# A gated cross-attention layer on one core: the feed-forward loop, the border and the first batch reordered, two small products cut into smaller array tiles

### What is the reference?

```python
q, k, v = heads(layernorm(x), Wq, bq), heads(ctx, Wk, bk), heads(ctx, Wv, bv)
q_prime = relu(einsum('bhnd,fd->bhnf', q, Wqf))          # mapped queries
k_prime = relu(einsum('bhnd,fd->bhnf', k, Wkf)) * mask   # mapped keys, 64 features
kv = einsum('bhnf,bhne->bhfe', k_prime, v)               # key-value product, 64 x 32 per head
k_sum = sum(k_prime, axis=2)
out = (q_prime @ kv) / (q_prime @ k_sum + 1e-8)
x = x + tanh(g_xattn) * (out @ Wo.T + bo)
# feed-forward: RMS norm, int8 activations, ternary weights
h = quant(rmsnorm(layernorm(x)))
value, gate = split(h @ ternary(w_gv).T)                 # 2 x 2048 columns
u = quant(value * silu(gate))
x = x + tanh(g_ffn) * (layernorm(x) + u @ ternary(w_out).T)
```

### What does the change do?

The key-value product uses 32 array columns per product (four quarters) and one column of ones per head, so there are twice as many products with 33 moving columns each; ScalarE spreads the one denominator column over 32 when it copies the product out, in two instructions. The mapped keys use tiles of 32 rows and 64 columns, again twice as many products, and begin per chunk of the keys. In the feed-forward loop VectorE does the whole norm of tile i first, then the down product's output row, then the products of tile i-1; ScalarE takes in tile i+1 first; the last four down products come after all gate and value products, on two banks. The turn of the second context tile moves behind the mapped keys, and the loads and set-up of the first batch stand in another order.

```diff
-    VROW = HD + NH * HD + HD
+    HV = HD + 1
...
+            def out_bank(t):
+                return bank[WO if t in (NTILE - 3, NTILE - 1) else OUT]
...
                     load_key_weight(0)
-                    load_ctx(0, 0)
-                    for m in range(1, KC):
-                        load_key_weight(m)
-                    load_x(0)
-                    load_weight("v", wv_ld)
+                    for j, (t0, n) in enumerate(TT):
+                        sp.dma_start(ctx_nat[0:n, 0, j, :], ctx_dram[0, t0:t0 + n, :]).then_inc(first_ld[j], 16)
+                    load_key_weight(1)
+                    load_key_weight(2)
...
                     def kv_copy(b):
                         act.wait_ge(kv_mm, b + 1)
-                        nc.scalar.activation(kv_sb[:].rearrange("f p e -> f (p e)"), kv_bank(b)[:], ACT.Copy).then_inc(kv_ok, 1)
+                        src = kv_bank(b)[:, 0:NP * HV].rearrange("f (i w e) -> f i w e", w=2, e=HV)
+                        pairs = [[NP * 2 * HD, P], [4 * HD, NP // 2]]
+                        nc.scalar.activation(bass.AP(kv_sb, 0, pairs + [[3 * HD, 2], [1, HD]]), src[:, :, :, 0:HD], ACT.Copy)
+                        nc.scalar.activation(bass.AP(kv_sb, HD, pairs + [[HD, 2], [1, HD]]),
+                                             src[:, :, :, HD:HV].to_broadcast((P, NP // 2, 2, HD)), ACT.Copy).then_inc(kv_ok, 1)
...
+                    for i in range(3, NTILE):
                         if active(i, -1):
                             take_in(i + 1)
+                        u_bf16(i - 2, 0)
+                        u_bf16(i - 2, 1)
+                        h_bf16(i)
+                        silu(i - 1, 0)
+                        base_row(i)
+                        for j in range(1, JB):
+                            silu(i - 1, j)
...
+                    for i in range(3, NTILE):
+                        residual_norm(i)
+                        weighted(i)
+                        scales(i)
+                        rounded(i)
+                        if i < NTILE - 1:
+                            out_row(i - 3)
+                        for j in range(JB):
+                            products(i - 1, j)
+                        u_scale(i - 1)
+                    for j in range(JB):
+                        products(NTILE - 1, j)
+                    u_scale(NTILE - 1)
+                    for t in range(NTILE - 4, NTILE):
+                        out_row(t)
...
                         for p in range(NP):
                             for j, (t0, n) in enumerate(TT):
-                                for q in range(2):
+                                for quarter in range(4):
+                                    q, part = divmod(quarter, 2)
                                     h = 2 * p + q
                                     c, k = divmod(h, HPC)
-                                    last = nc.tensor.matmul(
-                                        kv_bank(b)[q * FD:(q + 1) * FD, p * 2 * HD:(p + 1) * 2 * HD].rearrange("f (a e) -> f a e", a=2),
-                                        kmap[0:n, kmap_tile(b, j), (k * KC + c) * FD:(k * KC + c + 1) * FD],
-                                        v_and_ones(j, n, h, ones_first=p % 2), start=(j == 0), stop=(j == NT - 1))
+                                    f0 = (k * KC + c) * FD + part * HD
+                                    last = nc.tensor.matmul(kv_bank(b)[quarter * HD:(quarter + 1) * HD, p * HV:(p + 1) * HV],
+                                                            kmap[0:n, kmap_tile(b, j), f0:f0 + HD], vones[0:n, j, h * HV:(h + 1) * HV],
+                                                            start=(j == 0), stop=(j == NT - 1))
...
                     def mapped_keys(g, r, tiles):
...
-                        for j in tiles:
-                            t0, n = TT[j]
-                            for c in range(KC):
-                                for k in range(HPC):
...
-                                    last = nc.tensor.matmul(dst[k][0:n, cols], kT[rows, c, t0:t0 + n], fmap_k[rows, :],
-                                                            start=True, stop=True)
+                        for c in range(KC):
+                            if tiles[0] == 0:
+                                pe.wait_ge(kt_ok, (g * GB + r) * KC + c + 1)
+                            for j in tiles:
+                                t0, n = TT[j]
+                                for s0 in range(0, n, P // 2):
+                                    sn = min(P // 2, n - s0)
+                                    for k in range(HPC):
...
+                                        last = nc.tensor.matmul(dst[k][s0:s0 + sn, cols], kT[rows, c, t0 + s0:t0 + s0 + sn], fmap_k[rows, :],
+                                                                start=True, stop=True)
...
                             if not opening:
-                                pe.wait_ge(kt_ok, (b + 1) * KC)
                                 mapped_keys(g, r, (0, 1))
                                 kv(b - 1)
-                            mapped_keys(g, r, (2,))
+                                mapped_keys(g, r, (2,))
+                                if turns:
+                                    transpose_ctx(g, mode, r + 1, 1)
...
-                    for i in range(3, NTILE + 3):
-                        if active(i, 0):
-                            project(i)
-                        if active(i, 3):
-                            t = i - 3
...
-                        if active(i, 1):
-                            gate_values(i - 1)
+                    for i in range(3, NTILE - 1):
+                        project(i)
+                        down(i - 3)
+                        gate_values(i - 1)
+                    project(NTILE - 1)
+                    gate_values(NTILE - 2)
+                    gate_values(NTILE - 1)
+                    for t in range(NTILE - 4, NTILE):
+                        down(t)
```

More of the change, by code:

```diff
@@ L194, in flamingo_gated_layer @@
             wk_ld = [sem(f"wk_ld{m}") for m in range(KC)]
+            first_ld = [sem(f"first_ld{j}") for j in range(NT)]
             ctx_ld = [sem(f"ctx_ld{i}") for i in range(2)]
@@ L375, in load_x @@
                     def load_x(g):
-                        if not (isinstance(g, int) and g == 0):
-                            sp.wait_ge(x_t, g * GB)
+                        sp.wait_ge(x_t, g * GB)
                         sp.dma_start(x_nat[0:SQ, :, :], x_dram[bass.ds(g * GB, GB)].rearrange("r p d -> p r d")
@@ L485, in _ @@
                     sp.dma_start(mask_nat, a["mask_BxS2_ff1"]).then_inc(small_ld, 16)
[L486 to L488 removed]
+                    load_weight("v", wv_ld)
+                    sp.dma_start(bias_col[:, 0, :], a["L0_xattn_bq"].rearrange("(c p) -> p c", p=P),
+                                 allow_slow_non_contiguous=True).then_inc(small_ld, 16)
+                    load_weight("q", wq_ld)
                     sp.dma_start(bv_bc[:], a["L0_xattn_bv"].partition_broadcast(P)).then_inc(bv_ld, 16)
@@ new lines, in turn_u, with store_tile @@
+                    def turn_u(t):
+                        for w in range(2):
+                            sp.wait_ge(uq_ok, t * 2 + w + 1)
+                            if w == 0 and t >= 2:
+                                sp.wait_ge(out_mm, t - 1)
+                            sp.dma_start(uT[:, t % 2, 8 * w:8 * w + 8, :], uq[:, w * HID // 2:(w + 1) * HID // 2], transpose=True
+                                         ).then_inc(uT_ld[t % 2], 16)
+                    def store_tile(t):
+                        if t:
+                            sp.wait_ge(out_st, t * 16)
+                        sp.wait_ge(o_ok, t + 1)
+                        sp.dma_start(out_rows[t * P:(t + 1) * P, :], o_sb[:, t % 2, :]).then_inc(out_st, 16)
@@ new lines, in _ @@
+                    for i in range(2, NTILE):
+                        if i == 4:
+                            store_attn(B - 1)
+                        if active(i, -2):
+                            load_tile(i + 2)
+                        turn_u(i - 2)
+                        turn_h(i)
+                        if 3 <= i < NTILE - 1:
+                            store_tile(i - 3)
+                    turn_u(NTILE - 2)
+                    store_tile(NTILE - 4)
+                    store_tile(NTILE - 3)
@@ L552, in _ @@
+                    turn_u(NTILE - 1)
+                    store_tile(NTILE - 2)
+                    store_tile(NTILE - 1)
                     sp.wait_ge(out_st, 16 * NTILE)
@@ L760, in group @@
                                     hi_x(g, mode, c)
-                                if opening and c < 2:
-                                    setup_weight("k", c + 2, c + 2)
+                                if opening and c == 0:
+                                    for m in range(2, KC):
+                                        setup_weight("k", m, m)
```

(127 more changed lines are left out.)

103 lines of the change are left out of this document (40 added, 63 removed).

### What does the profiler show before the change?

One profiled execution on the slowest core, in us unless ns is written; L12 is line 12 of the kernel. 1 busy time (PEld: TensorE's weight loads), 2 busy tenths in 40 slices (PEclk: granted clock), 3 DMA queues, 4 the chain that ended last, 5 costly groups with the idle time before them and its releaser, 6 DMA issues.

```text
span 1308.4 us, 29144 instructions
## 1 busy us (share of the span) xinstructions
PE 1246.7 (95%) x12579; PEld 976.6 (75%) x12579; DVE 754.9 (58%) x1326; ACT 541.1 (41%) x926; POOL 256.0 (20%) x239
## 2 busy tenths in 40 slices
PE   6999999999999999999999999999879999999996
PEld 6898989988989988898989899888434444444442
DVE  5255526535644653663565275356757777777774
ACT  4454444534343444234343434343424434443442
POOL 1011101101100100110111021012223443344331
PEclk9999999999999999999999999999989999999998
DMA  6335322332331223333223232524334443444333
GB/s 179 96 106 172 118 78 80 92 87 71 109 94 57 69 71 79 87 99 88 62 71 93 66 101 69 151 64 132 100 87 97 107 107 89 102 106 103 89 81 77
DMA packets 182432, 123.85 MB, mean 95 GB/s; under 512 B 123232, under 2 KB 148352, under 8 KB 182176
## 3 DMA queue, kind: packets, MB, share of 16 engines
q1 hardware_dynamic: 182304, 121.98, 34.4%
HBM read 79.87 MB, written 19.40 MB: 76 GB/s over the span
## 4 chain that ended last, share of the span: by engine, by line
PE 78%; DVE 8%; issue 7%; POOL 4%; DMA 1%; ACT 1%; SPq 0%; POOLq 0%; DVEq 0%; ACTq 0%
PE m_banks L1194 16%; PE m_banks L1195 15%; PE m_banks L1196 15%; PE bank L1291 7%; PE m_banks L1334 7%; PE bank L1486 3%; PE bank L1267 3%; PE m_banks L1448 3%; DVE um L1021 2%; PE m_banks L1421 2%; PE bank L1307 2%; DVE u L1017 2%; POOL uround L642 2%; POOL aT_lo L595 1%; PE bank L1194 1%
## 5 line engine op out<-in xcount | busy, mean ns | idle before, releaser
L1194 PE MATMUL m_banks<-ctxT_hi,wkT_hi 128*128 128x362 f32 x512 | 171.8, 336 | 3.2 <-DVE wkT_lo L876 2.7
L768 ACT ACTIVATE kT_qT<-m_banks,bias_col 128x361 f32<-128x361 f32 x128 | 72.0, 564 | 243.2 <-PE m_banks L1196 238.4
L1101 DVE SCALAR_TENSOR_TENSOR vones<-m_banks,maskT,bv_masked 128x512 f32<-128x512 f32 (+1 forms) x96 | 72.1, 751 | 168.1 <-PE m_banks L1196 168.1
L1195 PE MATMUL m_banks<-ctxT_lo,wkT_hi 128*128 128x362 f32 x512 | 168.2, 328 | 0.0
L1196 PE MATMUL m_banks<-ctxT_hi,wkT_lo 128*128 128x362 f32 x512 | 167.9, 328 | 0.0
L896 DVE TENSOR_TENSOR ctxT_lo<-bank,ctxT_hi 128x512 fp32r<-128x512 f32 (+1 forms) x95 | 62.7, 660 | 173.1 <-ACT ctxT_hi L668 172.9
L1194 PE MATMUL m_banks<-wvT_hi,ctxT_hi 128*128 128x512 f32 (+1 forms) x384 | 157.6, 410 | 0.0
L577 POOL TENSOR_TENSOR bv_masked<-bv_bc,maskT 128x1536 f32<-128x1536 f32 x32 | 89.8, 2808 | 326.4 <-DVE vones L1101 321.5
L1196 PE MATMUL m_banks<-wvT_hi,ctxT_lo 128*128 128x512 f32 (+1 forms) x384 | 151.2, 394 | 0.0
L1195 PE MATMUL m_banks<-wvT_lo,ctxT_hi 128*128 128x512 f32 (+1 forms) x384 | 151.2, 394 | 0.0
L1448 PE MATMUL m_banks<-wgvT,hT 128*128 128x512 bf16 x560 | 129.4, 382 | 4.5 <-DVE u L1017 3.2
(11 more groups left out here) (144 smaller groups left out, 2151.8 us busy)
## 6 DMA issues: line engine op xcount, KB each, us to landing
ctx_nat<-in_ctx SPq DMA_DIRECT2D x32, 512.0 KB, 5.0
w_stage<-in_L_ffn_w_gv SPq DMA_DIRECT2D x32, 512.0 KB, 4.1
w_stage<-in_L_ffn_w_out SPq DMA_DIRECT2D x16, 512.0 KB, 4.3
ctx_nat<-in_ctx SPq DMA_DIRECT2D x32, 210.0 KB, 5.4
x_nat<-in_x SPq DMA_DIRECT2D x8, 800.0 KB
attn_scratch<-attn_sb SPq DMA_DIRECT2D x32, 200.0 KB, 3.8
attn_in<-attn_scratch SPq DMA_DIRECT2D x25, 256.0 KB, 3.0
x_in<-in_x SPq DMA_DIRECT2D x25, 256.0 KB, 3.4
```

Source lines behind the costliest of these rows:

```text
L768: nc.scalar.activation(kT[:, c, :], m_bank(("kt", r, c))[:, 0:SK], ACT.Identity, bias=bias_col[:, 1, c:c + 1]).then_inc(kt_ok, 1)
L1101: nc.vector.scalar_tensor_tensor(vones[0:n, j, HD:HD + NH * HD], m_bank(("v", r, j))[0:n, :], maskT[0:n, j, b:b + 1], bv_masked[0:n, j, :] ...
L1194: nc.tensor.matmul(out_, lh, rh, start=(k == 0), stop=False)
L1195: nc.tensor.matmul(out_, lh, rl, start=False, stop=False)
```

### How long did it take before?

| | |
|---|---|
| time, median of 3 runs | 1312.93 us (1311.26 to 1317.76) |
| the profiled execution's own time | 1310.08 us |
| its span in the trace | 1308.4 us |
| granted TensorE clock, mean of the span | 0.992 |
| PE matmul busy | 1246.7 us, 95%, 12579 instructions |
| PE weight load busy | 976.6 us, 75% |
| DVE busy | 754.9 us, 58% |
| ACT busy | 541.1 us, 41% |
| POOL busy | 256.0 us, 20% |

### Faster or slower?

New time over old: 1.122, so slower.

The changed kernel took 1474.24 us (median of 4 runs, 1473.06 to 1474.72) against 1313.13 us before: a ratio of 1.122, with a 95% interval of 1.119 to 1.125. It is slower by 161 us, and the predicted 1241 us was wrong in size and direction.

The account below looks back on a forecast made before the run. TensorE was taken to bound the kernel, its matmuls filling 95% of the span. The sum was 1312.93 - 42 (reshaped products) - 20 (low half) - 7 (turned u) - 3 (first batch) = 1241 us, range 1205 to 1285 us.

Parts of the forecast that it names:

- The step that failed: In the batches: TensorE's matmuls bound them and hardly ever wait, so time taken from its instructions is gained at the end.
- 42 us of it in the sum: Mapped keys and key-value product: 1.4 us saved per batch, rounded down to 42 us for 32 batches.
- 2.2 us for the mapped keys: Mapped keys per batch: eight tiles with half the weight columns, estimated at 2.2 us for the 2.98 us.
- 2.4 us for the key-value product: Key-value product per batch: 33 columns through four tiles; 3.02 us scales to 1.56 us, taken as 2.4 us.
- The rival: Both reshaped products: 31 ns per instruction whatever its tile, adding 190 us, ending near 1473 us; slower by over 0.5%: 0.09.
- 20 us from the low half of the next tile: Feed-forward part: ScalarE taking the low half in first removes 20 us of TensorE's 24.2 us of waits.
- 7 us from the turned u: Feed-forward part: waits for the turned u, 8.2 us, shrink by 7 us as down products fill the last chain.
- The 3 us that I counted for the reordered first batch: First batch: its changed order was counted as a gain of 3 us.

### Why was the prediction wrong?

**The main cause.** The change doubled the instructions of two small products, and TensorE then couldn't be supplied with them: it stood idle for 132.5 us with nothing shown that it waited for. All 65 pauses of more than 0.9 us from 60 us to the end of the attention end at the same place of a block of 256 instructions, 1.2 to 1.6 us after a packet of instructions has landed, and where two follow each other a block comes every 3.4 to 4.0 us. The lower clock behind these stalls cost, by the sum below, about 79 us more. With both tile shapes put back alone the kernel took 1308.1 us instead of 1474.2 us, and one such pause was left, as before the change. With the same instructions in another order, half of the key-value product in front of the last key chunk and half behind it, this idle time fell to 19.2 us and the time to 1378.0 us. With the key-value products nearly twice as long but no more of them it fell to 1427.1 us.

**The step that failed** was that TensorE's matmuls bound the batches and hardly ever wait, so that what the array saves is a gain at the end, 42 us of it in the sum. The price of one instruction in the array was judged well: I had forecast 2.2 us for the mapped keys (2.98 us before) and 2.4 us for the key-value product (3.02 us before), and undisturbed they take 2.33 us (1.51 + 0.82 us, with the small key tiles alone) and 2.05 us of running time. What wasn't asked was at what rate instructions reach the engine; a wait for them stood in the sum at nothing, with no reason given. Before the change a small matmul and its load took 31 ns, 15.3 ns per instruction, within the 13 to 16 ns at which blocks come to a waiting engine. The kernel stood at the edge of its supply, and the change made it ask for an instruction every 5 to 6 ns over some 770 instructions of a batch.

**The rival named the right time for a wrong reason.** Beside the forecast stood another way: a price of 31 ns per instruction record whatever its tile, which gave 1473 us, within 2 us of the measured time. That is luck, for the price falls: the two shapes, with the same number of added instructions each, cost 82.8 us and 23.4 us alone and 166 us together, and the records of the new shapes start every 10 to 12 ns where they run. The Trainium skill, page "TensorEngine Tiling (Array Packing)", section "Instruction Overhead", gives about 60 cycles of overhead per matmul, by estimate 25 ns at 2.4 GHz. As a price that matmuls pay one after the other the trace doesn't bear it out: 192 matmul records in 2.05 us of running time on four column tiles are 10.7 ns each, less than half of that; on one of the four tiles they are 43 ns apart.

**The sum of the loss.** Between the kernel with both shapes and the turn of the second context tile put back and the changed one, the attention grew by 179.7 us (920.5 to 1100.2 us). The moved turn is 18.2 us of it. The stalls are 132.5 us, the faster products would give back about 50 us (1.6 us in 31 batches), and what remains, some 79 us, is put down to the lower clock after the stalls. The remainder is a difference, but the traces bear out its kind and size. Counted from start to start over the attention, the products that kept their shapes (turns of the context, attention, values) took 401 us in place of 343 us, about 5 us of that by the moved turn, and the reshaped products gave back only 24 us. The clock was at 0.50 for 222 us of the attention, against 3 us with all put back. The attention product alone, 1024 records, shows it (busy us and mean ns, first before the change, then after):

```profile
L1307 PE MATMUL bank<-qmap,kv_sb 64*64 64x100 f32 x1024 | 29.7, 253 | 1.3 <-issue 1.3
L1339 PE MATMUL bank<-qmap,kv_sb 64*64 64x100 f32 x1024 | 51.7, 376 | 0.8 <-issue 0.8
```

And the kernel with the longer products won 47 us though its products grew by as much as its stalls shrank.

**The feed-forward part** was forecast to win 27 us (20 us from the low half of the next tile, 7 us from the turned u) and won 19.2 us, 20.9 us with both shapes and the turn put back. The waits for the low half of the next tile (24.2 us) went away as said, and those for the turned u over the whole part went from 18.5 to 3.1 us. But 26.9 us of waits for VectorE's products came, where there had been 3.2 us, since VectorE now does the whole norm of a tile and the output row before it takes up the products: a wait moved rather than left.

**The moved turn** wasn't in the sum at all. Without the second transpose in front of them the mapped keys follow the last key chunk too closely and wait 0.42 us for ScalarE's output in most batches, 12.2 us in all. The 3 us that I counted for the reordered first batch had no row behind them and didn't show: with both shapes and the turn put back the feed-forward part begins 2.4 us later than before the change, which includes the first batch.

### What carries over to other kernels?

Before cutting matmuls into more and smaller ones, count the instructions of the dense stretch (each matmul and each load is one) and divide its time by them: here 256 or more in a row at 5 to 6 ns each stalled the engine in many batches, while with the products of before, at 15.3 ns, there was one such stall in the whole attention. If the tiles are worth it, spread such products between long matmuls, or make each one longer. A gap put down to "issue" in the middle of one product, always the same number of instructions after the last or a multiple of it, is the mark of it.

### What did the runs show of the hardware?

TensorE's instructions came in packets of 16 KB, 256 instructions: 48 more packets for 12288 more instructions. In the changed kernel two blocks in a row that TensorE waited for were 3.4 to 4.0 us apart; in one batch each, a block of 127 matmuls with their loads took 3.41 and 3.46 us from start to start, whether its products had 33 or 62 columns. TensorE went on 1.2 to 1.6 us after such a packet had landed. A pause of 1.93 us, after one of 1.92 us and 1.5 us of work, was followed by 4.5 us at half the clock, and in another kernel a pause of 1.43 us, after one of 2.08 us and 2.0 us of work, was not. Making matmuls longer can so make a kernel faster, here 1427 us in place of 1474 us.
